# A macaron layer on one core: more unread products of constants on TensorE ahead of both expert loops and of the Q/K products

## The chip, the cores and the metric

The kernel runs on one core of a Trainium2 chip. The metric is the device time of one execution in microseconds (us). Engines are named as in the profile: PE is TensorE, DVE VectorE, ACT ScalarE, POOL GpSimd, SP SyncE; PEld is TensorE's load of the stationary operand.

## The reference, cut to what matters

The input x has 1024 rows (2 x 512) of 256 numbers. A mixture-of-experts layer, an attention layer and the same mixture-of-experts layer again are added to it, each on a normalised copy:

```python
x = x + 0.5 * ffn(layernorm(x))      # 16 routed experts, top 2 of them per row, and a shared one
x = x + attention(layernorm(x))      # 16 heads of 16, causal, with a linear decay in the scores
x = x + 0.5 * ffn(layernorm(x))
```

with, inside `ffn` (h = 256, i = 128):

```python
probs = softmax(xt @ Wr.T + bias); topk_val, topk_idx = top_k(probs, 2)
w = topk_val / (sum(topk_val) + EPS)
y_e = (silu(xt @ Wg[e]) * (xt @ Wu[e])) @ Wd[e]
out = sum over the two experts of w * y_e, plus (silu(xt @ sWg) * (xt @ sWu)) @ sWd
```

Attention projects Q, K and V, adds the decay to the causal scores, takes a softmax, multiplies by V and projects once more.

## The kernel before

The program is written engine by engine, each engine's instructions in the order of the text, with semaphores between them; nothing is scheduled by a planner. `pe`, `dve`, `act`, `pool` and `sp` are the five instruction streams. An engine that meets a wait holds everything behind it.

**A mixture-of-experts layer** (`ffn(f)`, f = 0 for the first and 1 for the second). Router logits and the top two of them are worked out by VectorE in `route`, with counts and ranks by products on TensorE; the result is for each row and each of its two choices a slot. GpSimd scatters the normalised rows to these slots in device memory (`scatter`, line 566): four groups of four tiles of 128 rows, two choices (k) times two halves, one indirect DMA per tile, 16 in all, each group with one semaphore of `s_sc`. Meanwhile TensorE does the shared expert over the eight tiles (`gate_up`, `hidden_turn`, `down`), and VectorE adds its sums to `res` (line 1347, signal `s_ysh`). In the first layer VectorE also makes the low parts of the expert weights (`split_low`, line 1230, signal `s_wlo_v`); every product of float32 is done as three products of a high and a low part.

Then comes the loop over NB = 31 blocks of 128 slots (`over_blocks`). SyncE, after all four `s_sc`, loads two blocks at a time (line 416, `xp`, signals `s_xb`). For a block TensorE turns its rows (line 969, two transposes), ScalarE copies the high part (line 722), VectorE subtracts to get the low part (line 1357), TensorE multiplies with the block's expert (line 314: six products for gate and up), turns the hidden tile (line 893), multiplies down (three products at line 314), VectorE copies (line 1369), GpSimd scatters the result (line 577, signals `s_ys`). The stages of four successive blocks are staggered. Ahead of the loop stand six products whose result nobody reads:

```python
            def keep_busy(to, n):
                for _ in range(n):
                    pe.matmul(to[:], ident_b[:], below_b[:, None, :].to_broadcast([P, QT, P]), start=True, stop=True,
                              skip_group_check=True)
```

They multiply two constants, 128x512 in bf16, into a bank of the accumulation memory that is not in use then. In the trace they have line 878.

**Between the first loop and attention** SyncE loads the results back (`yg`, line 438), VectorE adds them to `res` with the gates (`combine`, line 1402, signals `s_cm0` and `s_cmb`), takes statistics (`s_mv`) and normalises pairs of tiles (line 1245, `s_xn`); ScalarE takes the square root (line 661); TensorE turns each pair (`turn`, line 871, four transposes), ScalarE copies the high part (line 668) and VectorE subtracts for the low part (line 1253, `s_tlo`). After two pairs the Q/K products (`qk_product`, line 321) begin. There, too, stand unread products, seven behind the first load of results and four behind each of the two turns.

What follows (parts of Q and K stored and loaded back, scores, softmax, the projection, the second layer) is not touched until the second layer's loop.

## Time and profile before

| | us |
|---|---|
| median of three runs | 347.35 |
| lowest and highest of them | 347.01, 348.08 |
| span of the profiled execution, from its first instruction to its last | 348.3 |
| TensorE busy in it (share of the span) | 260.2 (75%) |
| VectorE, ScalarE, GpSimd busy | 245.2, 168.0, 156.8 |

The profiled execution is one of its own; its time is its span, 0.95 us above the median of the three runs. An engine's busy time is a sum over the whole span, and stages with different limits lie in it, so what a stage is worth has to be read in that stage. PEclk is the clock that TensorE was granted, as a share of 2.4 GHz; in this trace it has two levels, 1.00 and 0.50 (1.2 GHz). Matmuls are pipelined, and their ends are modelled, so two successive rows can overlap; the distance from start to start is the pace.

### The profile page before, as it was taken

To read this page: it belongs to the slowest core of one execution; us is meant where nothing else is said; L and a number is where in the kernel's file an instruction comes from. 1 tells how busy PE (TensorE), PEld (TensorE's weight loads), DVE (VectorE), ACT (ScalarE), POOL (GpSimd) and SP (SyncE) were. 2 spreads that over 40 slices of the span, in tenths; PEclk is the share of its full clock that TensorE was granted. 3 is DMA by queue.
4 is the path that set the end of the run, shared out by engine and by line. 5 is a ranking of instruction groups with operands and counts; after the bars stand their busy time and mean duration, and the time that the engine had idled before them with its cause. 6 is when DMAs were issued, how large, how long until landed. Compare 5 with 4: busy or idle time off the path is not lost.

```text
span 348.3 us, 6358 instructions
## 1 busy us (share of the span) xinstructions
PE 260.2 (75%) x1815; PEld 187.6 (54%) x1815; DVE 245.2 (70%) x800; ACT 168.0 (48%) x433; POOL 156.8 (45%) x248
## 2 busy tenths in 40 slices
PE   1827637999991788988999999988469089999900
PEld 0627525999980355544333333557257059999700
DVE  8787593788876971757899998458576018888725
ACT  3477431556553156457666677773523015655400
POOL 7207880476665003302767754310037704777620
PEclk9976865999996599998999999999859559999955
DMA  7996829155512507992533300000002261456037
GB/s 255 400 361 222 307 95 298 44 151 148 166 35 71 172 25 196 239 269 83 125 94 91 93 2 3 2 2 0 0 32 107 93 194 44 153 153 205 18 114 247
DMA packets 30472, 46.23 MB, mean 133 GB/s; under 512 B 5391, under 2 KB 23573, under 8 KB 30056
## 3 DMA queue, kind: packets, MB, share of 16 engines
q1 hardware_dynamic: 24776, 33.97, 31.5%
q0 software_dynamic: 5664, 11.87, 11.0%
q8 instruction: 16, 0.26, 0.3%
q14 instruction: 16, 0.13, 0.1%
HBM read 27.98 MB, written 20.61 MB: 140 GB/s over the span
## 4 chain that ended last, share of the span: by engine, by line
PE 44%; DVE 19%; DMA 11%; POOL 10%; issue 9%; ACT 4%; SPq 1%; POOLq 0%; DVEq 0%; ACTq 0%
PE bank L314 16%; PE bank L1074 6%; POOL slots_x L566 5%; PE bank L1037 5%; PE bank L1050 4%; POOL results L577 3%; PE bank L321 3%; PE bank L969 3%; DVE bank L1458 3%; DVE wl L1230 3%; DMA results<-ysb,xp 3%; DMA yg<-results 2%; DMA w_raw<-in_experts 2%; PE bank L878 2%; DVE xn L1245 2%
## 5 line engine op out<-in xcount | busy, mean ns | idle before, releaser
L577 POOL DMA_INDIRECT results<-ysb,xp x62 | 60.9, 983 | 51.5 <-issue 35.6
L1458 DVE CUSTOM_DVE_ANT_0 bank<-bank,dec 128x512 f32<-128x512 f32 (+3 forms) x128 | 60.1, 518 | 12.8 <-PE bank L1037 11.9
L842 ACT ACTIVATE ct<-bank 128x512 f32<-128x512 f32 (+1 forms) x96 | 44.7, 518 | 17.4 <-PE bank L1050 16.5
L566 POOL DMA_INDIRECT slots_x<-xn,slot x32 | 33.8, 1056 | 33.2 <-DVE slot L1307 24.2
L314 PE MATMUL bank<-wh,xT_h 128*128 x124 | 41.6, 336 | 1.5 <-DVE xT_l L1357 1.5
L722 ACT ACTIVATE xT_h<-bank 128x256 fp32r<-128x256 f32 x62 | 23.8, 385 | 38.7 <-PE bank L969 36.8
L623 POOL TENSOR_SCALAR_AFFINE_SELECT ct<-ct 128x256 f32<-128x256 f32 x64 | 24.7, 407 | 39.5 <-ACT ct L842 39.3
L676 ACT ACTIVATE sg<-bank 128x128 f32<-128x128 f32 x78 | 21.6, 277 | 38.0 <-PE bank L314 38.0
L1330 DVE TENSOR_TENSOR hm<-sg,bank 128x128 f32<-128x128 f32 x78 | 22.4, 287 | 24.8 <-ACT sg L676 24.7
L1357 DVE TENSOR_TENSOR xT_l<-bank,xT_h 128x256 fp32r<-128x256 f32 x62 | 26.3, 424 | 18.7 <-ACT xT_h L722 18.7
L1037 PE MATMUL bank<-stk_q,stk_k 96*128 96x512 bf16 (+3 forms) x128 | 34.3, 310 | 2.4 <-DMA stk_q<-parts_d 0.9
L314 PE MATMUL bank<-wl,xT_h 128*128 x124 | 35.9, 289 | 0.0
L314 PE MATMUL bank<-wh,xT_l 128*128 x124 | 35.8, 289 | 0.0
L1050 PE MATMUL bank<-stk_k,stk_q 120*128 120x512 bf16 (+3 forms) x128 | 32.3, 310 | 2.0 <-DMA stk_k<-mT 2.0
L314 PE MATMUL bank<-wh,hT_h 128*128 (+1 forms) x78 | 29.3, 376 | 3.2 <-DVE res L1347 2.7
L878 PE MATMUL bank<-below_b,ident_b 128*128 128x512 bf16 x35 | 14.5, 572 | 22.3 <-DMA slots_x<-xn,slot 9.8
L1369 DVE COPY ysb<-bank 128x256 f32<-128x256 f32 x62 | 25.8, 415 | 1.7 <-PE bank L314 0.8
L893 PE MATMUL bank<-ident,hm 128*128 128x128 f32 x78 | 22.4, 287 | 5.9 <-DVE hm L1330 5.8
L314 PEld LDWEIGHTS bank<-wh,xT_h 128*128 128x128 f32 x124 | 24.6, 198 | 2.6 <-issue 2.5
L969 PE MATMUL bank<-ident,xp 128*128 128x128 f32 x124 | 25.2, 290 | 0.5 <-issue 0.4
L1037 PEld LDWEIGHTS bank<-stk_q,stk_k 96*128 96x128 bf16 x128 | 11.0, 97 | 25.8 <-DVE mmax L1458 21.4
L314 PEld LDWEIGHTS bank<-wl,xT_h 128*128 128x128 f32 x124 | 24.9, 201 | 0.0
(188 smaller groups left out, 665.9 us busy)
## 6 DMA issues: line engine op xcount, KB each, us to landing
xp<-slots_x SPq DMA_DIRECT2D x30, 257.0 KB, 2.9
w_raw<-in_experts SPq DMA_DIRECT2D x17, 384.0 KB, 7.5
yg<-results SPq DMA_DIRECT2D x16, 256.0 KB, 4.8
slots_x<-zeros SPq DMA_DIRECT2D x2, 1285.0 KB, 11.4
parts_d<-part SPq DMA_DIRECT2D x6, 384.0 KB, 5.0
stk_k<-parts_d SPq DMA_DIRECT2D x8, 192.0 KB, 3.8
stk_q<-parts_d POOLq DMA_DIRECT2D x8, 192.0 KB, 4.4
slots_x<-zeros SPq DMA_DIRECT2D x1, 1413.5 KB, 7.2
```

The source lines that it names most:

```text
L314: mm = eng.matmul(to, xs(k, a), ws(k, b), start=i == 0, stop=i == len(terms) - 1)
L566: pool.indirect_dma_start(slots_x, where, xn[:, t, :], None)\
L577: pool.indirect_dma_start(results, where, ysb[c % RING][:], None, bounds_check=4 * N - 1, oob_is_err=False).then_inc(s_ys[c % RING], 16)
L623: pool.affine_select(out=pair, in_=pair, compare_op=ALU.is_ge, fill=0.0, base=0, pattern=[[0, 2], [1, P]], channel_multiplier=-1).then_inc ...
L722: act.activation(xT[b % 2][0][:], bank[b % 2][:, 0:D].rearrange("p (k t) -> p k t", k=KT), ACT.Copy).then_inc(s_xth, 1)
L842: act.activation(ct[n % 6][:, a:b], bank[2 + i][:, 0:b - a], ACT.Exp).then_inc(s_exp, 1)
L969: mm = pe.transpose(bank[b % 2][:, k * P:(k + 1) * P], xb[b % XRING][:, k * P:(k + 1) * P], ident[:])
L1037: pe.matmul(bank[s_bank[num % 3]][:, 0:(i + 1) * P], stk_k[g % NSTK][0:STK, u, i * P:(i + 1) * P], stk_q[g % NSTK][0:STK, u, 0:(i + 1) * P ...
L1050: mm = pe.matmul(to[:, at:at + SEQ - j * P], q[:, u, j * P:(j + 1) * P], k[:, u, j * P:SEQ], start=at == 0, stop=True, skip_group_check=True)
L1357: dve.tensor_tensor(xT[b % 2][1][:], bank[b % 2][:, 0:D].rearrange("p (k t) -> p k t", k=KT), xT[b % 2][0][:].bitcast(F32), ALU.subtract). ...
L1369: dve.tensor_copy(ysb[r][:], bank[6 + (j - 3) % 2][:, 0:D]).then_inc(s_ye, 1)
L1458: dve.tensor_tensor_reduce(s_i, s_i, dec[:, SEQ - w:SEQ], 1.0, NEG, ALU.add, ALU.max, mmax[g % 2][:, n % G * QT + i:n % G * QT + i + 1])\
```

## The change

Nothing is computed differently. Only unread products, and signals that place them, are added or moved:

- **Signals.** Of the last group of four scatters (second choice, second half: tiles 4 to 7) the first three each signal a semaphore of their own, `s_one[0]` to `s_one[2]`; only the last signals `s_sc[3]`. SyncE waits for all seven instead of four before it loads blocks; TensorE waits for the last.
- **First layer's loop.** Eight unread products stand directly behind the shared expert's last product, with no wait ahead of them, three more behind `s_one[1]`, and three instead of six behind the waits for the last shared sum (`s_ysh`), the weights' low parts and the last scatter.
- **Second layer's loop.** Five stand behind the third group of scatters (`s_sc[2]`), then four, four and three behind `s_one[0]`, `s_one[1]`, `s_one[2]`, then five instead of six behind the last scatter.
- **Both loops.** Two stand behind the second block's transposes, ahead of the first expert product.
- **Q/K.** Six stand behind the last scatter of results, five instead of seven behind the first load of results, four behind the first combined tile, five behind the statistics of the first pair, two behind the fourth combined tile; behind the two turns six and five instead of four and four.

```diff
+        s_one = [sem(f"s_one{i}") for i in range(3)]
...
-                for i in range(4):
+                for i in range(3):
                     sp.wait_ge(s_sc[i], 16 * NT // 2 * (f + 1))
+                sp.wait_ge(s_sc[3], 16 * (f + 1))
+                for i in range(3):
+                    sp.wait_ge(s_one[i], 16 * (f + 1))
...
+                            own = k and NT // 2 <= t < NT - 1
                             pool.indirect_dma_start(slots_x, where, xn[:, t, :], None)\
-                                .then_inc(s_sc[2 * k + half], 16)
+                                .then_inc(s_one[t - NT // 2] if own else s_sc[2 * k + half], 16)
...
+                if f == 0:
+                    keep_busy(bank[5], 8)
+                    pe.wait_ge(s_one[1], 16)
+                    keep_busy(bank[5], 3)
                 pe.wait_ge(s_ysh, (f + 1) * NT)
+                if f:
+                    pe.wait_ge(s_sc[2], 16 * NT)
+                    keep_busy(bank[5], 5)
+                    for i in range(3):
+                        pe.wait_ge(s_one[i], 32)
+                        keep_busy(bank[5], 4 - i // 2)
                 if f == 0:
                     pe.wait_ge(s_wlo_v, E + 1)
...
                 pe.wait_ge(s_bex, f + 1)
-                pe.wait_ge(s_sc[3], 8 * NT * (f + 1))
-                keep_busy(bank[5], 6)
+                pe.wait_ge(s_sc[3], 16 * (f + 1))
+                keep_busy(bank[5], 5 if f else 3)
...
+                    if b == 1:
+                        keep_busy(bank[5], 2)
...
+            pe.wait_ge(*scattered(0, NB - 1))
+            keep_busy(bank[5], 6)
             pe.wait_ge(s_yg[0], 16)
-            keep_busy(bank[5], 7)
+            keep_busy(bank[5], 5)
+            pe.wait_ge(s_cmb, 1)
+            keep_busy(bank[5], 4)
+            pe.wait_ge(s_mv, NP_ + 1)
+            keep_busy(bank[5], 5)
+            pe.wait_ge(s_cmb, 4)
+            keep_busy(bank[5], 2)
             for r in range(2):
                 pe.wait_ge(s_xn, NP_ + r + 1)
                 turn(1, r)
-                keep_busy(bank[5], 4)
+                keep_busy(bank[5], 6 - r)
```

TensorE's stream at the entry of the first layer's loop, before: behind the shared expert's last down products stand the unread products (line 878) with all the waits on their first, then the load of the block's expert numbers and the transposes of the first two blocks, which wait for the rows (`s_xb0`).

```order
L314 MATMUL bank<-wl,hT_h 128x256
L314 MATMUL bank<-wh,hT_l 128x256
L878 MATMUL bank<-below_b,ident_b 128x512 [waits s_bex,s_sc3,s_wlo_v,s_ysh]
L878 MATMUL bank<-below_b,ident_b 128x512 x5
L961 TENSOR_LOAD bexi
L969 MATMUL bank<-ident,xp 128x128 [waits s_xb0]
```

The same place in the changed kernel (lines have moved by up to 15; 883 is the line of the unread products).

```order
L315 MATMUL bank<-wl,hT_h 128x256
L315 MATMUL bank<-wh,hT_l 128x256
L883 MATMUL bank<-below_b,ident_b 128x512 x8
L883 MATMUL bank<-below_b,ident_b 128x512 [waits s_one1]
L883 MATMUL bank<-below_b,ident_b 128x512 x2
L883 MATMUL bank<-below_b,ident_b 128x512 [waits s_bex,s_sc3,s_wlo_v,s_ysh]
L883 MATMUL bank<-below_b,ident_b 128x512 x2
L976 TENSOR_LOAD bexi
L984 MATMUL bank<-ident,xp 128x128 [waits s_xb0]
```

Eleven unread products have come ahead of the long wait, and three of six are left behind it.

TensorE's stream ahead of the Q/K products, before: unread products behind the first load of results (`s_yg0`), and behind each turn of a pair of tiles (line 871).

```order
L878 MATMUL bank<-below_b,ident_b 128x512 [waits s_yg0]
L878 MATMUL bank<-below_b,ident_b 128x512 x6
L871 MATMUL bank<-ident,xn 128x128 [waits s_xn]
L871 MATMUL bank<-ident,xn 128x128 x3
L878 MATMUL bank<-below_b,ident_b 128x512 x4
L321 MATMUL bank<-xnT_h,wa_h 128x512 [waits s_tlo,s_wap]
```

The same place in the changed kernel, as far as the first turn.

```order
L883 MATMUL bank<-below_b,ident_b 128x512 [waits s_ys2]
L883 MATMUL bank<-below_b,ident_b 128x512 x5
L883 MATMUL bank<-below_b,ident_b 128x512 [waits s_yg0]
L883 MATMUL bank<-below_b,ident_b 128x512 x4
L883 MATMUL bank<-below_b,ident_b 128x512 [waits s_cmb]
L883 MATMUL bank<-below_b,ident_b 128x512 x3
L883 MATMUL bank<-below_b,ident_b 128x512 [waits s_mv]
L883 MATMUL bank<-below_b,ident_b 128x512 x4
L883 MATMUL bank<-below_b,ident_b 128x512 [waits s_cmb]
L883 MATMUL bank<-below_b,ident_b 128x512
L876 MATMUL bank<-ident,xn 128x128 [waits s_xn]
```

One group of seven has become five groups, 22 in all, the first of them behind the last scatter of results (`s_ys2`) already.

TensorE's stream at the entry of the second layer's loop in the changed kernel; before, one group of six stood there with the waits for `s_sc3`, `s_bex` and `s_ysh` on its first.

```order
L883 MATMUL bank<-below_b,ident_b 128x512 [waits s_sc2,s_ysh]
L883 MATMUL bank<-below_b,ident_b 128x512 x4
L883 MATMUL bank<-below_b,ident_b 128x512 [waits s_one0]
L883 MATMUL bank<-below_b,ident_b 128x512 x3
L883 MATMUL bank<-below_b,ident_b 128x512 [waits s_one1]
L883 MATMUL bank<-below_b,ident_b 128x512 x3
L883 MATMUL bank<-below_b,ident_b 128x512 [waits s_one2]
L883 MATMUL bank<-below_b,ident_b 128x512 x2
L883 MATMUL bank<-below_b,ident_b 128x512 [waits s_sc3,s_bex]
L883 MATMUL bank<-below_b,ident_b 128x512 x4
```

The group has become five groups, each behind the landing of a further scatter.

## Rows read from the trace of the kernel before

**Rows 1.** Five stretches: length, busy (x) of PE, PEld, DVE, ACT, POOL; PEclk; DMA; GB/s.

```profile
48.60:62.10 13.50, 7.61 (x29) 5.65 (x30) 7.10 (x14) 1.93 (x7) 2.86 (x4) 0.50 0.65 214
64.60:97.20 32.60, 32.29 (x277) 31.98 (x275) 27.86 (x92) 19.09 (x70) 22.45 (x23) 1.00 0.48 143
106.60:123.50 16.90, 8.64 (x24) 3.56 (x24) 13.55 (x38) 2.21 (x6) 3.47 (x3) 0.50 0.40 125
161.20:164.50 3.30, 3.30 (x14) 1.53 (x12) 3.12 (x13) 2.48 (x6) 1.90 (x6) 0.50 0.00 0
270.60:287.30 16.70, 7.07 (x25) 4.71 (x26) 1.56 (x4) 1.43 (x4) 5.92 (x7) 0.50 0.47 150
```

**Rows 2.** Timeline of PE, first entry: start, length (us), line, operation, [idle before].

```profile
48.29 0.28 PE L314 MATMUL bank<-wh,hT_l 128*128 128x256 f32 x1
53.90 2.72 PE L878 MATMUL bank<-below_b,ident_b 128*128 128x512 bf16 x6 [5.33 <-DVE wl L1230]
56.41 1.06 PE L969 MATMUL bank<-ident,xp 128*128 128x128 f32 x4
58.06 0.58 PE L314 MATMUL bank<-wh,xT_h 128*128 x1 [0.59 <-DVE xT_l L1357]
...
63.16 0.38 PE L969 MATMUL bank<-ident,xp 128*128 128x128 f32 x2
...
64.56 0.38 PE L969 MATMUL bank<-ident,xp 128*128 128x128 f32 x2
```

**Rows 3.** Timeline of all engines, 51.9 to 56.0.

```profile
51.99 1.81 DVE L1230 TENSOR_TENSOR wl<-w_raw,wh 128x768 fp32r<-128x768 f32 x2
52.03 2.95 SPq L416 DMA_DIRECT2D xp<-slots_x  x6
```

**Rows 4.** The tile xp between 52.0 and 52.3: first load, issue to landing.

```profile
DMA to landing us min/median/max: 2.6/2.6/2.6
```

**Rows 5.** Timeline of all engines ahead of the Q/K products, 116.9 to 123.6.

```profile
117.89 1.12 PE L871 MATMUL bank<-ident,xn 128*128 128x128 f32 x4 [2.33 <-DVE xn L1245]
...
118.80 1.91 PE L878 MATMUL bank<-below_b,ident_b 128*128 128x512 bf16 x4
119.05 0.60 ACT L668 ACTIVATE xnT_h<-bank 128x512 fp32r<-128x512 f32 x1 [3.23 <-PE bank L871]
...
120.06 0.73 DVE L1245 TENSOR_SCALAR xn<-res,mv,rstd 128x256 f32<-128x256 f32 x2
...
121.76 1.91 PE L878 MATMUL bank<-below_b,ident_b 128*128 128x512 bf16 x4
...
122.64 0.69 DVE L1253 TENSOR_TENSOR xnT_l<-bank,xnT_h 128x512 fp32r<-128x512 f32 x1 [0.45 <-ACT xnT_h L668]
...
123.47 0.52 PE L321 MATMUL bank<-xnT_h,wa_h 128*128 128x512 f32 x1
```

**Rows 6.** Timeline of all engines at the second entry, 277 to 290.

```profile
277.06 0.96 POOL L566 DMA_INDIRECT slots_x<-xn,slot  x1 [0.30 <-issue]
279.59 2.94 SPq L416 DMA_DIRECT2D xp<-slots_x  x6
279.65 2.72 PE L878 MATMUL bank<-below_b,ident_b 128*128 128x512 bf16 x6 [9.80 <-DMA slots_x<-xn,slot]
...
282.33 1.11 PE L969 MATMUL bank<-ident,xp 128*128 128x128 f32 x4
...
284.03 0.58 PE L314 MATMUL bank<-wh,xT_h 128*128 x1 [0.59 <-DVE xT_l L1357]
...
289.12 0.41 PE L969 MATMUL bank<-ident,xp 128*128 128x128 f32 x2
```

**Rows 7.** Timeline of PE, 241.5 to 244.7.

```profile
243.12 0.66 PE L871 MATMUL bank<-ident,xn 128*128 128x128 f32 x4 [0.39 <-DVE xn L1245]
243.61 1.03 PE L878 MATMUL bank<-below_b,ident_b 128*128 128x512 bf16 x4
```

## The prediction

> **What bounds the kernel now.** I read the engines' busy time and granted clock over chosen stretches first, then the order of events on TensorE at the three places that the change touches, then who ends the waits there. The first view [rows 1] is to show that TensorE's clock stands at its lower level (0.50, 1.2 GHz) in a stretch of 13.5 us around the entry of the first layer's loop, in one of 16.9 us between that loop and the Q/K products, and in one of 16.7 us around the entry of the second loop. In each TensorE is busy for only 7 to 9 us. Each holds a wait of TensorE and then its first real work, which so runs at half speed.
>
> First entry [rows 2]: the last shared product starts at 48.29, then TensorE waits. Its wait ends when VectorE has written the last low parts of the weights: two splits from 51.99, 1.81 us together [rows 3], so at 53.80. Only then come six unread products, 53.90 to 56.41, 0.42 us each. The first block's rows had been asked for at 52.03 [rows 3] and landed 2.6 us later [rows 4], at 54.63: the six stand 1.8 us in front of data that is there. The transposes start at 56.41, the first expert product at 58.06, and the fifth block's transposes at 63.16. From there a block takes 1.40 us (63.16 to 64.56), TensorE without a gap. So in the loop TensorE is the bound, and what its start gains, its end gains.
>
> Before the Q/K products [rows 5] VectorE, ScalarE and TensorE hand two pairs of tiles on in a chain: normalise, transpose, copy, subtract. TensorE's link is 1.12 us for four transposes (117.89), against 0.66 us for the same four at the upper clock (2.4 GHz) later in the kernel [rows 7]. The second subtraction ends at 122.64 + 0.69 = 123.33, and the first Q/K product starts at 123.47, since four unread products from 121.76 at 0.43 us are still in front of it.
>
> Second entry [rows 6]: here GpSimd sets the time. TensorE has waited 9.80 us when the last scatter, issued at 277.06, has landed; the load issued at 279.59 lands as the six unread products end, and the transposes start at 282.33. The expert products start at 284.03 at half speed, and the fifth block's transposes come at 289.12.
>
> **The change part by part.** Signals: three scatters of the last four get semaphores of their own, so SyncE has three more waits to pass before the loads of either loop. No row shows such a wait by itself. It costs nothing if all have passed when SyncE looks, and at most what SyncE takes for a whole issue, 2.95 / 6 = 0.49 us [rows 3], for the three. I take 0.2 us, between the two, on the path at both entries.
>
> First entry: eight unread products now stand ahead of the wait and three behind the second of the last scatters. Eight at 0.42 run from 48.5 to 51.9, three more to 53.2 at most; all of that lies in TensorE's idle time before 53.80 and costs nothing. If that cover were gone (the splits ending at 52), it would cost up to 1.2 us. Three instead of six follow the wait: 53.90 to 55.2 at half clock, to 54.6 at full (0.26 us each by [rows 7], tail included). The rows land at 54.63 + 0.2. So the transposes start at 54.85 to 55.2, a gain of 1.2 to 1.55 us, whatever the clock does.
>
> The clock: in the trace it rises at the second entry after some 3 us of unbroken products (284.03 to 287.4) and at the first after 4 (58.06 to 62.1). Up to 4.7 us of products without a break stand ahead of 53.90 now, so I take it that the clock is up when the transposes start at 54.85. Then the copies and subtractions take as long as before, the transposes half, and the first expert product starts 1.4 us later, at 56.25. From there to the fifth block's transposes TensorE has 18 gate/up products, four transposes of rows, two of hidden tiles and three down products. A block of 1.40 us is twelve such instructions, 0.12 us each; two blocks and six gate/up products, less three down products, are 3.15 us, with 0.15 for the pipe's first hand-overs: 59.55 against 63.16. **First entry: 3.6 us**; bounds 1.05 (no clock) and 3.75. The two unread products behind the second block's transposes take 0.45 us inside the 1.0 us in which the first copy and subtraction run anyway; at half clock 0.86, just covered.
>
> Q/K: products stand behind five signals from the last scatter of results on, 22 in number, and six and five behind the two transposes instead of four. The 22 take 9.4 us at half clock and 4.8 at full. They begin earlier than the seven did, with the last results still to be loaded, and the seven left 2.33 us of idling before 117.89; I take the clock as up there. Then the first four transposes end 0.45 us sooner, ScalarE's copy (119.05) and the square root queued behind it start sooner by as much, and the second pair is normalised 0.3 us sooner (120.06; VectorE's combination becomes the limit there). With 0.45 from the second transposes its copy starts 0.75 sooner, the subtraction likewise; five unread products at 0.22 end before it. Q/K starts at 122.55 instead of 123.47. **Gain 0.9 us**; bounds: below.
>
> Second entry: 21 unread products in five pieces, each behind a further scatter's landing. Four scatters at 1.27 us and a copy of 0.2 before 277.06 is 271.8, and with 2.5 us of landing the first piece starts at about 274.3. At half clock 21 products are 9.0 us; at full 4.6. With the clock up in between they end before the rows land at 282.5 and cost nothing. The first expert product then starts at 283.9, at full speed, the fifth block's transposes at 283.9 + 3.15 + 0.15 = 287.2 against 289.12. **Gain 1.9 us**; bounds +0.1 and a loss of 1.0 (all 21 at half clock end at 283.3, 0.9 behind the rows).
>
> **The sum.** 3.6 + 0.9 + 1.9 = 6.4 us. Against the profiled execution, 348.3 - 6.4 = 341.9; its span is 0.95 us above the median of the runs, 347.35. Against that median the time is **340.95 us**. I count nothing in attention: one stretch of 3.3 us there (161.2 to 164.5) runs at half clock though TensorE is busy throughout [rows 1]. The wait ahead of it stays; if the clock doesn't fall there after the shift, up to 1.65 us more come back; a like fall elsewhere would cost as much.
>
> The Trainium skill, page "TensorE: Matmul & The Clock Gate", Part 1, section "What's actually happening", speaks against such a sum: it says the warm-up is worth under 1% of a typical span, differs from run to run, and that nobody should fit to a count of cold products. By it the clock's share, 5.05 of my 6.4 us, would be at most 3.5 (an estimate, 1% of 347) and the time 342.5 or more. The three stretches of [rows 1] show 47 us at the lower level, in which TensorE is busy 23; halving the real work in it alone is what I priced.
>
> **The rivals.** *The clock comes back only in part.* It rises when TensorE has been busy and falls again when it idles, at moments that the program doesn't set; between the pieces of unread products there are gaps of about a microsecond (53.2 to 53.9, 116.5 to 117). For it: it rose after 3 us in one place and 4 in another. Against: the stretches of unread products are longer than either. If the share at the first entry is lost (3.6 - 1.3), 343.3; if that of the second, 342.9; with both and Q/K, 346.1. The sentence of the Trainium skill above is this rival.
>
> *The extra products get in the way.* At Q/K, if the clock is still low: six products from 118.80 at 0.43 end at 121.4, where the second transposes were ready at 120.81, and five behind those end at 124.4 where Q/K stood ready at 123.33: 0.95 us lost. At the second entry 1.0. It decides if the clock is low at both; together with the 1.05 that the first entry gains in any case the time is 348.25. For it: [rows 5] shows four at 0.43 already delay Q/K by 0.14. Against: 22 products stand ahead now where there were seven with 2.33 us of idling behind them.
>
> *It does nothing:* if the loops were bound by GpSimd's scatters or by the loads, an earlier start would be waited away, 347.35. Against: TensorE is busy 32.29 of 32.60 us of the first loop [rows 1].
>
> **How the numbers follow.** Forecast (all three raised) 0.57, part of it 0.28, in the way 0.09, nothing 0.06. About 0.3%, 1.04 us, is what can be told here from no change. The first two are faster; of the third and fourth half is within 0.3% and part beyond it. Low end: 340.95 less the 1.65 of attention, 339.3, and 0.3 for a first entry without hand-over losses and waits passed at once: 339.0. High end: two of the three shares of the clock lost, 345.2. Faster 0.85, same 0.08, slower 0.07.
>
> **What would show it.** Step 1: the first loop's transposes at 54.85 and the next products at 0.28 us instead of 0.41; its fifth block at 59.5. Step 2: four transposes before Q/K in 0.66 us, Q/K 0.9 sooner than the last results would give. Step 3: unread products at the second entry ending before the transposes, the following ones at 0.28 us. I am wrong if the granted clock is 0.50 where those products start, if the load lands later than 54.9, or if a later wait in attention is longer by what was gained.

## The result and the profile after

| | us |
|---|---|
| changed kernel, median of 20 runs (lowest, highest) | 345.62 (341.94, 349.40) |
| kernel before, median of 20 runs beside them | 347.53 (344.30, 349.86) |
| ratio, with its 95% interval | 0.9928 (0.9900 to 0.9955) |
| span of the profiled execution, after (before: 348.3) | 342.8 |

The change makes the kernel faster, by 1.6 to 3.5 us, where 6.4 were forecast; 345.62 lies above the range of 339.0 to 345.2. The direction was right, the size was not. All ratios and their intervals leave out the runs that took over 1.5% more than the fastest of their kernel (here 6 of 20 after and 2 of 20 before), and where such a run was the traced one, another trace was taken, up to twice. Means are over all runs; here they are 345.91 and 347.55 us, 1.6 apart. In every run of this case the time is 1.7 to 1.9 us more than the span, so the profiled execution of the kernel before took about 350.05 us, and that of the changed kernel took 344.57. So one pair of traces shows a gain of 5.5 us and the repeated runs one of about 2. Both are to be explained.

First the trace. The mean granted clock rose from 0.869 to this, on the one line that the profile has for the core:

```profile
core 0: 342.8 us, clock 0.906
```

The stretches that answer to [rows 1] (length, busy of PE, PEld, DVE, ACT, POOL, then PEclk, DMA share, GB/s), each stretch at the lower level followed by the one behind it:

```profile
43.20:50.00 6.80, 4.95 (x14) 2.62 (x15) 6.80 (x13) 2.04 (x4) 5.86 (x6) 0.50 0.23 81
54.10:59.90 5.80, 5.43 (x43) 4.73 (x42) 3.56 (x11) 3.04 (x12) 0.00 (x0) 1.00 1.00 335
101.20:108.00 6.80, 3.42 (x8) 1.02 (x9) 4.34 (x11) 0.75 (x2) 3.72 (x3) 0.50 0.35 96
108.00:117.60 9.60, 7.55 (x35) 3.00 (x34) 9.42 (x28) 1.67 (x4) 0.00 (x0) 1.00 0.47 152
268.40:275.20 6.80, 4.48 (x11) 1.66 (x12) 0.00 (x0) 0.00 (x0) 4.61 (x6) 0.50 0.31 109
275.20:284.00 8.80, 7.15 (x45) 4.74 (x44) 2.43 (x8) 2.38 (x9) 0.00 (x0) 1.00 0.58 179
```

Where there were 13.5, 16.9 and 16.7 us at 0.50, there are three times 6.8, and each ends while the unread products run. The real work directly behind them runs at 1.00.

TensorE at the first entry, which answers to [rows 2] (start, length, line, operation, idle before); L984 are the transposes, L315 the expert products:

```profile
47.35 3.84 PE L883 MATMUL bank<-below_b,ident_b 128*128 128x512 bf16 x11
52.47 0.81 PE L883 MATMUL bank<-below_b,ident_b 128*128 128x512 bf16 x3 [1.28 <-issue]
53.63 0.66 PE L984 MATMUL bank<-ident,xp 128*128 128x128 f32 x4 [0.35 <-DMA xp<-slots_x]
54.12 0.59 PE L883 MATMUL bank<-below_b,ident_b 128*128 128x512 bf16 x2
55.08 0.38 PE L315 MATMUL bank<-wh,xT_h 128*128 x1 [0.37 <-DVE xT_l L1382]
...
58.56 0.38 PE L984 MATMUL bank<-ident,xp 128*128 128x128 f32 x2
...
59.94 0.38 PE L984 MATMUL bank<-ident,xp 128*128 128x128 f32 x2
```

The transposes take 0.66 us instead of 1.06 and now wait for the rows' landing themselves; the unread products are no longer in front of data that is there. The last split and the load beside it, which answer to [rows 3]:

```profile
50.56 1.81 DVE L1255 TENSOR_TENSOR wl<-w_raw,wh 128x768 fp32r<-128x768 f32 x2
50.76 2.43 SPq L417 DMA_DIRECT2D xp<-slots_x  x5
```

Both come 1.3 to 1.4 us earlier than in [rows 3], though what VectorE and GpSimd do ahead of them differs only in the semaphores that three scatters signal. Nothing in the change's code reaches that part of the 5.5 us.

Ahead of the Q/K products (L876 turns a pair of tiles, L322 is the first product; the rows answer to [rows 5]):

```profile
104.45 5.52 PE L883 MATMUL bank<-below_b,ident_b 128*128 128x512 bf16 x15 [4.33 <-DMA results<-ysb,xp]
...
112.80 0.66 PE L876 MATMUL bank<-ident,xn 128*128 128x128 f32 x4 [0.24 <-DVE xn L1270]
...
113.29 1.46 PE L883 MATMUL bank<-below_b,ident_b 128*128 128x512 bf16 x6
...
115.35 0.66 PE L876 MATMUL bank<-ident,xn 128*128 128x128 f32 x4 [0.60 <-DVE xn L1270]
...
115.84 1.24 PE L883 MATMUL bank<-below_b,ident_b 128*128 128x512 bf16 x5
...
117.51 0.47 PE L322 MATMUL bank<-xnT_h,wa_h 128*128 128x512 f32 x1 [0.43 <-DVE xnT_l L1278]
```

Both turns take 0.66 instead of 1.12, and Q/K now waits for the subtraction, not for unread products. The second turn before, which [rows 5] leaves out:

```profile
120.85 1.12 PE L871 MATMUL bank<-ident,xn 128*128 128x128 f32 x4
```

The second entry, answering to [rows 6]: TensorE, with SyncE's first load and GpSimd's last scatter.

```profile
270.72 6.93 PE L883 MATMUL bank<-below_b,ident_b 128*128 128x512 bf16 x21 [3.89 <-DMA slots_x<-xn,slot]
...
273.24 0.96 POOL L571 DMA_INDIRECT slots_x<-xn,slot  x1 [0.30 <-issue]
...
276.13 0.90 SPq L417 DMA_DIRECT2D xp<-slots_x  x2
...
278.94 0.66 PE L984 MATMUL bank<-ident,xp 128*128 128x128 f32 x4 [1.29 <-DMA xp<-slots_x]
...
280.39 0.38 PE L315 MATMUL bank<-wh,xT_h 128*128 x1 [0.36 <-DVE xT_l L1382]
...
283.89 0.41 PE L984 MATMUL bank<-ident,xp 128*128 128x128 f32 x2
```

The load follows the last scatter by 2.89 us, 0.36 more than in [rows 6] (277.06 to 279.59), and the products ran out 1.29 us before the rows came.

**Where the 5.5 us of this pair lie.** Earlier load issue at the first entry, ahead of the change: 1.3. From it to the sixth block's transposes (12.53, now 9.18): 3.35. From there to the first combination: 0.45. Combination to Q/K (11.10, now 10.21): 0.9. Q/K to the last scatter (153.59, now 155.73): 2.1 lost; TensorE has two stretches of 3.4 us at 0.50 there now (135.2 and 152.4) instead of the one of [rows 1]. Last scatter to the sixth block (13.49, now 12.06): 1.4. The rest 0.2. So the three places give 5.7 in this pair, near the 6.4 forecast; but then why do the runs show 2?

### The profile page after: what moved, and what is told of

It is laid out like the page before. It is cut to its first block, busy times and chain, and to the rows that moved or that the text cites. A ratio compares the mean times of both kernels' runs of the same rounds, so it can differ in the third digit from the quotient of the medians.

```text
span 342.8 us, 6451 instructions
## 1 busy us (share of the span) xinstructions
PE 267.2 (78%) x1860; PEld 187.0 (55%) x1860; DVE 244.8 (71%) x800; ACT 167.1 (49%) x433; POOL 156.2 (46%) x248
## 4 chain that ended last, share of the span: by engine, by line
PE 46%; DVE 17%; POOL 11%; DMA 11%; issue 7%; ACT 5%; SPq 1%; POOLq 0%; DVEq 0%; ACTq 0%
PE bank L315 19%; POOL slots_x L571 9%; PE bank L1091 6%; PE bank L1054 5%; PE bank L322 4%; PE bank L984 4%; DVE bank L1483 3%; PE bank L1067 3%; DMA results<-ysb,xp 3%; DVE res L1427 2%; DMA yg<-results 2%; DMA stk_k<-parts_d 2%; PE bank L898 2%; DVE xn L1270 2%; DMA slots_x<-xn,slot 2%
## 5 line engine op out<-in xcount | busy, mean ns | idle before, releaser
L315 PE MATMUL bank<-wh,xT_h 128*128 x124 | 40.2, 324 | 0.9 <-DVE xT_l L1382 0.9
L315 PE MATMUL bank<-wh,xT_l 128*128 x124 | 34.8, 280 | 0.0
L315 PE MATMUL bank<-wl,xT_h 128*128 x124 | 34.7, 280 | 0.0
L883 PE MATMUL bank<-below_b,ident_b 128*128 128x512 bf16 x80 | 24.7, 456 | 10.4 <-DMA results<-ysb,xp 4.3
L1067 PE MATMUL bank<-stk_k,stk_q 120*128 120x512 bf16 (+3 forms) x128 | 31.3, 302 | 0.6 <-ACT ct L847 0.4
L315 PE MATMUL bank<-wh,hT_h 128*128 (+1 forms) x78 | 29.5, 378 | 2.9 <-DVE res L1372 2.3
L602 POOL DMA_DIRECT2D stk_q<-parts_d x24 | 12.2, 513 | 28.6 <-DMA parts_d<-part 20.9
L984 PE MATMUL bank<-ident,xp 128*128 128x128 f32 x124 | 23.5, 274 | 2.0 <-DMA xp<-slots_x 1.6
L315 PEld LDWEIGHTS bank<-wh,xT_h 128*128 128x128 f32 x124 | 23.4, 189 | 2.7 <-issue 2.6
```

Source lines behind the costliest of these rows:

```text
L315: mm = eng.matmul(to, xs(k, a), ws(k, b), start=i == 0, stop=i == len(terms) - 1)
L984: mm = pe.transpose(bank[b % 2][:, k * P:(k + 1) * P], xb[b % XRING][:, k * P:(k + 1) * P], ident[:])
L1067: mm = pe.matmul(to[:, at:at + SEQ - j * P], q[:, u, j * P:(j + 1) * P], k[:, u, j * P:SEQ], start=at == 0, stop=True, skip_group_check=True)
```

## Experiments

In the expectations, "the fifth block" is counted from nought: it is the sixth, the one that starts its transposes at 64.56 in [rows 2]. The three intervals used throughout are these: **first entry**, from SyncE's first load to the sixth block's transposes; **Q/K**, from the first combination to the first Q/K product; **second entry**, from the last scatter's issue to the sixth block's transposes.

**1, 2. Both kernels again**, unchanged, twelve runs each.

> The kernel before, once more, unchanged. Theory 1 (the profiled execution of before was an unfavourable one: how long the clock stays low differs between executions of one kernel): the span is 1 to 4 us below 348.3, and the way from the end of the last weight split to the sixth block's transposes, 10.76 us there, is 8 to 10 us. Theory 2 (given back later: the entries gain what was forecast in every execution, and attention loses it): that way is 10.8 us again, and from the first Q/K product to the last scatter of the second layer it takes 153.6 us again.

> The changed kernel, once more. Theory 1: the entry takes 7.6 us again or up to 1 us more, Q/K to the last scatter 153 to 156, differing from the first profile by a microsecond or two in either direction. Theory 2: 7.6 us and 155.7 us again, the 2.1 us given back standing there each time. Time ratio to before 0.990 to 0.997 by both.

Measured: before 347.07 us median; changed 343.24, ratio 0.9935 (0.9893 to 0.9976). The traced executions took 350.87 and 342.69: the first is the slowest of its twelve. The intervals are 13.02, 10.80 and 13.60 in the one, 9.45, 10.36 and 12.08 in the other. Attention (Q/K to the last scatter) takes 154.01 and 153.91, so the 2.1 us lost there in the first pair are not lost in every execution. Neither theory held whole: the kernel before is not shorter than 348.3 (span 349.1) and its way from the last split to the sixth block is 11.3 us, which speaks against theory 1; attention of the changed kernel doesn't repeat the 155.7, which speaks against theory 2. The kernel before had a ratio of 1.0035 (1.0002 to 1.0069) to 29 other runs of its own code, so a difference of 0.4% of the time, 1.2 us, can stand in a ratio without any cause in the code. What follows: the gain of the runs is about 2 us, and an execution of the kernel before may be 3 to 4 us off its median.

**3. The first entry's part alone** (with the signals; the second entry and Q/K as before):

```diff
-                if f:
-                    pe.wait_ge(s_sc[2], 16 * NT)
-                    keep_busy(bank[5], 5)
...
-                keep_busy(bank[5], 5 if f else 3)
+                keep_busy(bank[5], 6 if f else 3)
...
-                    if b == 1:
+                    if b == 1 and f == 0:
```

> Only the part of the change at the first layer's loop (signals, 8 + 3 + 3 unread products, the two behind the second block's transposes there). Theory 1: 1 to 2.5 us faster than before on average, and most of what the whole change brings, since three fewer products stand behind the wait in every execution, whatever the clock does. Theory 2: local gain 3.2 us, but time within 1 us of before.

Measured: 344.68 us, ratio 0.9969 (0.9928 to 1.0009): neither the 1 to 2.5 us of theory 1 nor a gain of nothing is excluded. First entry 9.70. In this trace the splits were done at 50.72, before SyncE's first load (51.52), so the three products behind the wait ran early, and the clock fell again (at 53.6) before the rows came:

```profile
51.45 0.81 PE L883 MATMUL bank<-below_b,ident_b 128*128 128x512 bf16 x3 [1.01 <-DMA slots_x<-xn,slot]
54.12 1.11 PE L978 MATMUL bank<-ident,xp 128*128 128x128 f32 x4 [1.86 <-DMA xp<-slots_x]
...
55.82 0.58 PE L315 MATMUL bank<-wh,xT_h 128*128 x1
```

The transposes are back at 1.11 us behind an idle time of 1.86. This is the rival "the clock comes back only in part", seen once. Second entry 11.94, though TensorE's code there is that of before.

**4. None at the three places.** The kernel before without its six (at both loops), seven and two times four unread products:

```diff
-                keep_busy(bank[5], 6)
...
-            keep_busy(bank[5], 7)
...
-                keep_busy(bank[5], 4)
```

> The kernel before without any unread products at the three places (they stay only ahead of the second layer's routing). Theory 1: the entries run at half clock throughout; the first entry's transposes start 1.7 us sooner than behind the six products (at the landing), but the next blocks take as long as in the profile of before; time within 1.5 us of before in either direction. Theory 2 says nothing else; a rival that the old products did harm (theory 3: in the way) has it 1 to 2 us faster than before.

Measured: 350.8 us, ratio 1.0161 (1.0107 to 1.0214), mean clock of its runs 0.860; both expectations, within 1.5 us of before and 1 to 2 us faster, missed. So the unread products of the kernel before were worth 3.7 to 7.4 us already: they delay real work and still pay. What is worth most had been taken before this change.

**5. Three instead of six behind the first wait**, nothing else:

```diff
-                keep_busy(bank[5], 6)
+                keep_busy(bank[5], 6 if f else 3)
```

> The kernel before with three instead of six unread products ahead of the first layer's loop, nothing else changed. If the count behind the wait is what the first entry gains (theory A), the time falls by 1.2 us on average, less where the last split ends before the scatter lands, as then the products run while the load is under way. If the raised clock is what it gains (theory B), the time stays or rises by up to 1 us, as fewer products keep TensorE busy.

Measured: 347.81 us, ratio 1.0018 (0.9981 to 1.0055). TensorE's rows at the entry and the stretch at the lower level:

```profile
52.56 1.44 PE L878 MATMUL bank<-below_b,ident_b 128*128 128x512 bf16 x3 [4.91 <-DVE wl L1230]
54.78 1.11 PE L969 MATMUL bank<-ident,xp 128*128 128x128 f32 x4 [0.78 <-DMA xp<-slots_x]
56.48 0.58 PE L314 MATMUL bank<-wh,xT_h 128*128 x1 [0.59 <-DVE xT_l L1357]
```

```profile
45.80:59.40 13.60, 6.48 (x23) 4.64 (x24) 8.19 (x15) 1.88 (x5) 5.20 (x5) 0.50 0.56 175
```

The traced entry is 10.69, yet the runs gain nothing that shows; the 1.2 us that the prediction gave the shorter group "whatever the clock does" lie outside the interval (at most 0.7). Fewer products in front of the loop alone don't pay.

**6. The Q/K part alone** on the kernel before, and **7. the second entry's part alone** (with the signals):

> Only the part ahead of the Q/K products. From the first combined tile to the first Q/K product: 10.2 us (0.7 less than in the two profiles of before, 11.1 and 10.8). Time 0.5 to 1 us faster than before on average. Its two loops are those of before: their entries show how much these differ between executions of one code: the first from SyncE's first load to the sixth block's transposes 11 to 13 us, the second from the last scatter 11.9 to 13.6.

> Only the part at the second layer's loop, with the signals. From the last scatter to the sixth block's transposes 12.0 us, against 13.5, 13.6 and 11.9 in profiles with the code of before: on average 0.5 to 1 us faster than before, of which the signals take back 0.2 at each entry.

Measured: Q/K alone 346.86 us, 0.9983 (0.9940 to 1.0026), its interval 10.37; second entry alone 345.71, 0.9953 (0.9915 to 0.9991), its interval 11.93. In the trace of the sixth kernel the second entry took 11.77 with the old code. The parts' ratios add to 0.95% (3, 6, 7), each with an interval of 0.4% either way, so they neither show nor exclude that the parts add up to the whole.

**8, 11, 14. Fewer signals.** SyncE waits for three counts instead of seven: two scatters share one signal, the last two another, and the products are regrouped to suit.

```diff
-                for i in range(3):
-                    sp.wait_ge(s_sc[i], 16 * NT // 2 * (f + 1))
-                sp.wait_ge(s_sc[3], 16 * (f + 1))
-                for i in range(3):
-                    sp.wait_ge(s_one[i], 16 * (f + 1))
+                sp.wait_ge(s_sc[2], 16 * NT // 2 * (f + 1))
+                sp.wait_ge(s_one[0], 32 * (f + 1))
+                sp.wait_ge(s_sc[3], 32 * (f + 1))
```

> The changed kernel with fewer signals and the first entry's waits split: SyncE waits for three semaphores instead of seven (two scatters share one, the first two groups are implied); at the first entry five unread products behind the last scatter and one behind the weights, instead of three behind both; at the second six, seven and five. If the signals cost 0.2 to 0.4 us at each entry and the clock falls between the products and the first blocks in some executions, it is 0.5 to 1 us faster than the changed kernel; if neither matters, the same within 0.5 us.

> The changed kernel with SyncE waiting for three signals instead of seven, again, beside the changed kernel in the same call. If a signal costs what the traces show (2.53 us from the last scatter to the load instead of 2.76 to 2.89), it is 0.25 us shorter at each entry, 0.5 us in all, a ratio 0.0015 below that of the changed kernel, 0.9925 against 0.994. Rival: the wait is hidden, both have the same ratio within 0.001.

> Three signals for SyncE instead of seven, beside the changed kernel and the one without extra signals in the same call. Signals as part of the missing gain: 0.3 to 0.5 us shorter than the changed kernel, ratio 0.990 to 0.992, and as fast as the one without them. Rival: all three within 0.001 of each other.

Measured: 344.2, 344.1 and 345.59 us; ratios 0.9912 (0.9872 to 0.9951), 0.9874 (0.9809 to 0.9938) and 0.9933 (0.9896 to 0.9971). Over 30 runs its mean is 344.9, that of the changed kernel over 56 is 345.3; the difference is within its error (0.5). At the second entry the load follows the last scatter by 2.53, 2.53 and 2.60 us, against 2.89, 2.76, 2.64 and 2.73 in the changed kernel.

**13. No extra signals**, the same products: eleven in one piece ahead of the first wait, sixteen behind the third group of scatters.

```diff
-                    keep_busy(bank[5], 8)
-                    pe.wait_ge(s_one[1], 16)
-                    keep_busy(bank[5], 3)
+                    keep_busy(bank[5], 11)
...
-                    keep_busy(bank[5], 5)
-                    for i in range(3):
-                        pe.wait_ge(s_one[i], 32)
-                        keep_busy(bank[5], 4 - i // 2)
+                    keep_busy(bank[5], 16)
```

> The changed kernel without the signals of its own for three scatters: SyncE waits for four signals as before; at the first entry eleven unread products stand in one piece ahead of the wait for the splits, at the second sixteen in one piece behind the first landing, then five. Theory A (the signals take 0.2 to 0.36 us at each entry, and pacing isn't needed): 0.5 us shorter than the changed kernel, a ratio of about 0.9915 against 0.993. Rival (pacing matters): TensorE idles for 2 us or more between the sixteen and the landing of the last scatter, the clock falls there in some executions, the second entry takes 13 us or more instead of 12, and the ratio is 0.995 or above.

Measured: 343.52 us, ratio 0.9884 (0.9834 to 0.9934), six runs; beside it the changed kernel had 0.9955 and the one with three signals 0.9933. The traced intervals are 8.94, 10.37 and 12.16. TensorE at the second entry:

```profile
268.66 6.77 PE L878 MATMUL bank<-below_b,ident_b 128*128 128x512 bf16 x21 [4.02 <-DMA slots_x<-xn,slot]
276.98 0.66 PE L974 MATMUL bank<-ident,xp 128*128 128x128 f32 x4 [1.54 <-DMA xp<-slots_x]
```

The transposes keep the upper clock, so in this trace pacing by signals isn't needed for it. Its median is the lowest of these three, and it is faster than the kernel before; that it beats the changed kernel is not shown, since the two intervals overlap. Its load follows the last scatter by 2.81 us with only four waits, so that the signals lengthen that step isn't shown either.

**9, 10, 12, 15, 16. More traces of both kernels**, to see how far an execution differs from the next.

> The unchanged kernel before, one more execution with its trace, to see how far its executions differ. Theory A (the profiled execution of the prediction was a slow one): where this execution's time is 349 us or more, the clock is low at all three places, with 12.5 us or more from SyncE's first load to the fifth block's transposes at the first entry, 11 us or more from the combination to Q/K and 13.4 us or more from the last scatter to the fifth block at the second entry; where it is 347.5 us or less, at least one of the three is about as short as in the changed kernel (under 10.8, 10.4 or 12.2). Theory B (the places always cost as much and the gain is given back later): the three are 12.5, 11 and 13.5 whatever the time, and attention and the rest take up the difference.

> The unchanged changed kernel, another profiled execution and twelve times beside the kernel below. Theory A: ratio 0.993 to 0.996; where the profiled execution takes 346 us or more, one of the three places has the clock low after all (over 10.5, 11 or 13 us), or the first load is issued after 51.5 us; where it takes 344 or less all three are short (9.5, 10.3, 12.1). Theory B: the three places are short in every execution and attention, from Q/K to the last scatter, takes 155.5 us or more in the long ones.

> The kernel before once more, the same expectations as for the third look at it: by theory A a time of 349 us or more goes with a low clock at all three places, one of 347.5 or less with at least one place as short as in the changed kernel (under 10.8, 10.4 or 12.2 us); by theory B the places are 12.5, 11 and 13.5 us in both cases.

> The changed kernel again. If the traced executions were lucky, this one's trace shows a time near the mean of its timed ones (345.3 us), with the first load issued after 51 us or a longer stretch elsewhere; ratio 0.993 to 0.995. If the gain is given back elsewhere, attention takes 155 us or more while the three places are short (9.3, 10.4, 12.0).

> The kernel before again. If its traced executions were unlucky, this one's time is nearer 347 than 350 us, and the three places are 12.4, 11.2 and 13 us on average over all its traces, not in each. If traced executions differ in kind from timed ones, its time is 349 us or more again.

Measured: the changed kernel 345.13 us, 0.9929 (0.9891 to 0.9967), and 345.07 us, 0.9955 (0.9911 to 1.0000). The traced executions of both kernels, all of them:

| traced execution | time | first entry | Q/K | attention | second entry |
|---|---|---|---|---|---|
| before, of the prediction | 350.05 | 12.53 | 11.10 | 153.59 | 13.49 |
| before, 1 | 350.87 | 13.02 | 10.80 | 154.01 | 13.60 |
| before, 9 | 349.96 | 11.19 | 11.39 | 154.43 | 11.96 |
| before, 12 | 348.30 | 12.83 | 10.62 | 153.17 | 13.82 |
| before, 16 | 347.96 | 12.20 | 11.35 | 154.89 | 11.82 |
| changed, of the result | 344.57 | 9.18 | 10.21 | 155.73 | 12.06 |
| changed, 2 | 342.69 | 9.45 | 10.36 | 153.91 | 12.08 |
| changed, 10 | 344.42 | 9.09 | 10.56 | 155.32 | 11.79 |
| changed, 15 | 342.86 | 8.97 | 10.19 | 153.98 | 12.04 |

Theory A asked that a time of 349 us or more go with a low clock at all three places; number 9 has 349.96 and two short places (its load was issued late, at 53.58), so in that strict form it fell. What holds is that the old code isn't always slow at a place. At the first entry the clock was low in all five traces, until 60.3 to 63.0 us; the second turn before Q/K found it up or rising in two (numbers 1 and 12, interval 10.80 and 10.62, against 11.10 to 11.39); at the second entry it was up by the first expert product in two (9 and 16). Three more traces have the old code of TensorE at the second entry: 3 with 11.94 and 6 with 11.77 are of the short kind, 5 with 13.95 of the long kind, so it is four of eight. The second entry of number 16, same code as [rows 6]:

```profile
279.55 2.72 PE L878 MATMUL bank<-below_b,ident_b 128*128 128x512 bf16 x6 [9.11 <-DMA slots_x<-xn,slot]
282.22 0.66 PE L969 MATMUL bank<-ident,xp 128*128 128x128 f32 x4
283.67 0.38 PE L314 MATMUL bank<-wh,xT_h 128*128 x1 [0.80 <-DVE xT_l L1357]
```

and the two stretches there:

```profile
272.00:282.20 10.20, 2.65 (x6) 0.73 (x6) 0.00 (x0) 0.00 (x0) 4.68 (x6) 0.50 0.37 121
282.20:288.70 6.50, 5.70 (x44) 5.08 (x44) 3.58 (x11) 3.06 (x12) 0.00 (x0) 1.00 0.58 171
```

The six unread products at half speed, 2.72 us, are the same to the digit as in [rows 6]; here the clock rose at their end, there 5 us later. At the first entry of number 9 the splits were done before the load was issued, and the six lay under the load:

```profile
50.14 1.81 DVE L1230 TENSOR_TENSOR wl<-w_raw,wh 128x768 fp32r<-128x768 f32 x2
...
53.58 1.40 SPq L416 DMA_DIRECT2D xp<-slots_x  x3
53.63 1.86 PE L878 MATMUL bank<-below_b,ident_b 128*128 128x512 bf16 x4 [6.49 <-DMA slots_x<-xn,slot]
```

Theory B, a regular loss in attention, isn't borne out: its mean is 154.0 us before and 154.7 after, with single values from 153.2 to 155.7. What goes with its length is how much of it TensorE spends at 0.50. In the 18 traces of whole kernels here, seven have no such time between the Q/K products and 240 us of the span (attention 153.6 us on the mean), eight one stretch of 3.4 us (154.5), and three 6.8 us (155.3): 0.9 us for each 3.4. The five traces before have 1, 1, 1, 0 and 2 times 3.4 us, the four of the changed kernel 2, 0, 2 and 0, the same mean. So no price of the change shows in it, while single executions differ by it.

Number 15 was to lie near 345.3 us if the earlier traces were lucky, and took 342.86; number 16 was to lie nearer 347 than 350 if those of the kernel before were unlucky, and took 347.96.

**17, 18. Both kernels cut off behind the first layer's combination.** Attention and the second layer are left out and the sums are stored as they stand, so the runs time the first entry without anything behind it. SyncE's stream, and each other engine returns at the same place:

```diff
             load_results(0)
+            for t in range(NT):
+                sp.wait_ge(s_cmb, t + 1)
+                sp.dma_start(out_v[:, t, :], res[:, t, :]).then_inc(s_out, 16)
+            sp.wait_ge(s_out, 16 * NT)
+            return
```

> The kernel before, ended behind the first layer's combination: attention and the second layer are left out, and the sums are stored as they stand. The combination starts at about 112 us in the traces, so about 118 us. It is the base for the next one. If the traced executions are like the timed ones, its traced execution lies near the mean of its timed ones; if the kernel before is unluckier when traced, it lies 1 us or more above.

> The changed kernel ended at the same place; it holds the first entry's part of the change and nothing of the two others. If the first entry gives in timed executions what the traces show (about 3 us) and it is lost later, it is 2.6 to 3.4 us shorter than the kernel before ended there. If the traced executions overstate the entry, it is 0.5 to 1.8 us shorter. If nothing is gained there, within 0.4 us.

Measured: before, cut, 121.75 us mean of six (119.91 to 123.55); changed, cut, 119.36 mean of five (118.47 to 119.85). The difference is 2.4 us with a standard error of 0.5: it lies between the two expected ranges, 0.2 below the one and 0.6 above the other, and its error leaves both open. The six runs before, cut, spread by 3.6 us; the two shortest of them alone (119.91 and 121.37) would make the difference 1.3 with an error of 0.8. So the size is not settled; over all runs a gain of nothing is excluded. The traced execution of the cut kernel before took 121.37, near the mean of its runs. TensorE in it:

```profile
52.62 2.72 PE L885 MATMUL bank<-below_b,ident_b 128*128 128x512 bf16 x6 [4.93 <-DVE wl L1238]
55.13 0.83 PE L976 MATMUL bank<-ident,xp 128*128 128x128 f32 x4
56.76 0.38 PE L314 MATMUL bank<-wh,xT_h 128*128 x1 [0.80 <-DVE xT_l L1365]
```

and in the changed one:

```profile
52.85 0.81 PE L890 MATMUL bank<-below_b,ident_b 128*128 128x512 bf16 x3 [1.37 <-issue]
53.75 0.66 PE L991 MATMUL bank<-ident,xp 128*128 128x128 f32 x4
...
55.21 0.38 PE L315 MATMUL bank<-wh,xT_h 128*128 x1 [0.37 <-DVE xT_l L1390]
```

In the old code the clock rose in the middle of the first transposes (0.83, not 1.06 nor 0.66), at 55.6, 4.8 us behind the load's issue; in [rows 1] that was 62.1, 10.1 us behind it. The entry takes 10.80 instead of 12.53, and 8.91 with the change: 1.9 us in this pair of traces.

## Why the prediction was wrong

**The step that failed is "The sum"**: the gain was worked out as what one execution loses to the low clock, 6.4 us, and taken whole off the median of the runs. That execution was no median one. The prediction put it 0.95 us above the median by comparing its span with the runs' times; its time was 350.05, 2.7 above, and in it the clock was low through all three places. On the mean of the traces the three places give 4.9 us, not 6.4. The term most over-sized is the second entry (1.0, not 1.9): there, and at the second turn before Q/K, the clock had risen by itself in two of five executions of the kernel before, and the change had little left to give. Of the 4.9 the runs show only 2.2; why is open (below).

Against its own execution the sum was near, but partly by luck: 348.3 - 6.4 = 341.9, and the changed kernel's first trace has 342.8, of which 1.3 came from ahead of the change and 2.1 went to attention. Most of the signs that the prediction named were there (transposes in 0.66 us, products behind them at 0.28 us, Q/K 0.9 us sooner after the combination): they test what the change does where the clock was low, and not how often it was low before. One sign of being wrong was there in the first pair, attention 2.1 us longer, and the next pair didn't repeat it.

**Signals, 0.2 us.** From last scatter to load, second entry: 2.54 on the mean of five traces before, 2.76 of four after. The size is as forecast; the cause is not shown, since the kernel without them has 2.81.

**First entry, 3.6 us.** In the first trace the steps came as forecast: the eleven products cost nothing, the transposes came 1.26 us behind the last split (1.05 forecast), took 0.66, the first expert product followed 1.45 later (1.40) and the fifth block's transposes 3.48 after it (3.30). In the traces of the table the interval fell by 3.2 on the mean (12.35, now 9.17). In the cut kernels it is 2.4 over all runs and 1.9 in the traces. The entry of one trace had been taken as the entry's price; the old code's interval ranges from 11.2 to 13.0 in the full kernel and was 10.8 in the cut one. The clock is one reason (it rose earliest in the cut kernel), and when the splits end is another: 1.3 to 1.8 us behind the load's issue in four of the five traces before, and 1.6 ahead of it in number 9 (11.19), where the six products lay under the load. The 1.2 us that three products fewer were to give "whatever the clock does" showed in no run by themselves (experiment 5).

**Q/K, 0.9 us.** In the first pair 0.89; on the mean of the traces 0.7 (11.05, now 10.33).

**Second entry, 1.9 us.** Mis-sized for a typical execution: 1.0 on the mean of the traces (12.94, now 11.99). Where the clock was still low in the old code (13.49, 13.60, 13.82), the change gives 1.65; against the two others (11.96, 11.82) the mean of the changed kernel (11.99) is no gain.

**The rivals.** "Partly back" is nearest in its times (up to 346.1), and one trace shows it at the first entry (experiment 3), but in all four traces of the changed kernel, the three with fewer signals and the one without extra ones, the four transposes take 0.60 to 0.66 us at both entries, the upper clock. In the traces, what came only in part is the loss in the old code. "In the way" is not seen at Q/K or the second entry in any of the four traces of the changed kernel, where TensorE idles for data at both (0.42 us or more). At the first entry the transposes follow the three unread products without a gap in two of the four: in number 15 the rows land just then, and in number 2, where the splits end late, the three may hold them up by a few tenths of a microsecond. "Nothing" is excluded by the interval of the result.

**The rule on the warm-up.** The page "TensorE: Matmul & The Clock Gate" of the Trainium skill, in Part 1, section "What's actually happening", says that the count of cold products changes from run to run and shouldn't be fitted. The trace agrees: the same six products were followed by low clock in [rows 6] and by the upper clock in number 16, at a difference of 1.7 us. The same sentence of the Trainium skill puts the penalty under 1% of a typical span; by it the prediction had 342.5 us or more, nearer than its sum. As a bound for this kernel, which has six to nine stretches at 0.50 in each full trace, it doesn't hold: without unread products the mean is 351.3 us, with the change 344.2 in the runs beside it, 2.1%.

**What stays open.** The three places give 3.2 + 0.7 + 1.0 = 4.9 us on the mean of the traces, and the repeated runs 2.2 (means of 150 runs before, 347.4, and 56 after, 345.3; standard error 0.3). The five traced executions before lie 2.0 above the mean of the runs (349.4), the four after 1.6 below theirs (343.6), and of the difference of 5.8 between them 1.0 lies ahead of the first entry, where nothing in the change's code reaches. The cut kernels put perhaps 0.8 of the missing 2.7 at the first entry, with an error of 0.5. The granted clock shows the same side of it: worked out from mean clock and span (an estimate), an untraced run of the kernel before has 86.0 us at 0.50 (126 runs) and one of the changed kernel 65.7 (52 runs), 20.4 less, where the traces have 89.8 and 63.4, 26.5 less. So the traces show more of the effect than the runs have. The luck of nine traces alone doesn't fit well: of the eight traces of kernels with all parts of the change (the result's, 2, 8, 10, 11, 13, 14, 15), seven took 1.0 to 3.5 us less than the mean of the other runs of the same kernel, and only 11 took more. Part of this is how traces came to be kept: without the runs that the ratios leave out the changed kernel's mean is 344.7, 0.6 lower. None of its traced executions is one of the long ones (345 to 350 us), in which a loss that no trace shows may lie. Where the rest of the 2.7 us goes is not settled, as the untraced runs give only a span and a mean clock.

## What to carry to other kernels

Price a stall from several executions, and hold the traced one's own time, not its span, against the runs first: a trace 2.7 us above the median can hold stalls that not every run has, and a gain counted from it has to be weighed with how often they occur. Unread products that fit into a wait which another engine ends cost nothing that the traces of the changed kernel show, those behind it can, and the first are worth most: the 27 old ones 1.6% of the time, 45 more 0.7%. When a stage is short and the end-to-end noise large, ending the program behind the stage narrows the question: eleven runs of 120 us gave the first entry's part with an error of 0.5 us. They should have been more, since the kernel before spreads as much when cut (3%).

## What the runs showed of the hardware

- Equal code ahead of the same wait finds TensorE's clock at either level: second entry of the kernel before, 13.49, 13.60, 13.82 against 11.96 and 11.82 us.
- The runs of one kernel spread by 3% (kernel before: 343.0 to 353.0), and over the 130 of them that have a clock on record the time falls with the mean granted clock (correlation -0.68, 1.8 us per 0.01). Between the kernels that slope doesn't hold: the mean clock rose from 0.875 to 0.905 and the time fell by 2.2 us, not 5. Part of the upper clock is granted while unread products run (50.0 to 51.2 and 108.0 to 110.0 us in the changed kernel's first trace), where no real work can gain by it.
- The time at 0.50 within attention goes with its length: 153.6, 154.5 and 155.3 us on the mean of traces with none, one and two times 3.4 us of it, whichever kernel.
- Work ahead of the change, equal in all kernels, brings the first entry's load between 50.15 and 53.58 us, as wide a spread as the whole effect looked for.
